# Two bounds from sums of squares on ScalarE, and a new order of steps, in an attention and feed-forward kernel

## The diff under test

The bounds of the first queries' weights (`("q", 0)`) and of the second x row (`("x", 1)`) are no longer the largest magnitude, reduced by VectorE, but the root of a sum of squares: ScalarE squares the 128 x 2048 elements with a small scale and accumulates the sum, and VectorE takes an approximate root by halving the bits. The squares themselves go into the buffer of the probabilities, which is not yet in use; the first `norm` waits for them. The low parts of two pieces of x, `("x", 0, 2)` and `("x", 1, 2)`, move from GpSimd to VectorE. Nearly all steps of the list stand in a new order, in the first, the repeated and the last part; the number of filler matmuls after the first `S` goes from 47 to 63. Of the order only the beginning is shown.

```diff
-    ("fetch", "wo", 0, 3), ("most", "k", 0), ("warm", 11, 0), ("table",), ("warm", 1, 4), ("most", "x", 0, 0), ("most", "x", 0, 1), ("K", 0),
-    ("most", "x", 0, 2), ("bits", "A"), ("most", "q", 0), ("Q", 0, 0), ("consts",), ("bits", "B"), ("most", "v", 0), ("turn", "A"), ("factor", "A"),
-    ("turn", "B"), ("factor", "B"), ("x", 0, 1), ("most", "x", 1), ("rows",), ("Q", 0, 1), ("x", 0, 2), ("K_lo", 0), ("x", 0, 3), ("bits", "C"),
-    ("x", 0, 0), ("Q", 0, 3), ("turn", "C"), ("factor", "C"), ("wv", 0, 0), ("Q", 0, 2), ("warm", 27, 1), ("S", 0, 0), ("warm", 1, 3), ("S", 0, 1),
-    ("warm", 8, 2), ("wv", 0, 1), ("S", 0, 2), ("exp", 0, 1), ("x", 1, 2), ("exp", 0, 0), ("warm", 10, 5), ("S", 0, 3), ("S", 1, 0), ("wq", 0, 0),
-    ("Q_lo", 0, 2), ("most", "o", 0), ("warm", 6, 8), ("inv", 0, 0), ("warm", 1, 7), ("S", 1, 1), ("wk", 0), ("warm", 11, 6), ("x", 1, 3),
-    ("fetch", "wq", 1, 0), ("S", 1, 2), ("exp", 0, 3), ("S", 1, 3), ("Vp", 0, 0), ("warm", 1, 9), ("Q_lo", 0, 1), ("x", 1, 0), ("bits", "D"),
-    ("Vp", 0, 3), ("norm", 0, 0), ("Vp", 0, 2), ("exp", 0, 2), ("exp", 1, 2), ("warm", 9, 10), ("fetch", "wk", 1), ("rest", 0, 0), ("inv", 0, 1),
-    ("exp", 1, 3), ("S", 2, 0), ("wq", 0, 2), ("S", 2, 1), ("norm", 0, 1), ("x", 1, 1), ("wq", 0, 3), ("rest", 0, 1), ("fetch", "wq", 1, 1),
-    ("S", 2, 2), ("exp", 2, 1), ("Vp", 0, 1), ("exp", 1, 1), ("inv", 1, 1), ("most", "k", 1), ("exp", 1, 0), ("inv", 1, 0), ("turn", "D"),
-    ("exp", 2, 0), ("wq", 0, 1), ("fetch", "wq", 1, 2), ("norm", 1, 0), ("fetch", "wq", 1, 3), ("K", 1), ("Q_lo", 0, 0), ("norm", 1, 1), ("S", 2, 3),
-    ("exp", 2, 2), ("factor", "D"), ("exp", 2, 3), ("rest", 1, 1), ("rest", 1, 0), ("S", 3, 0), ("wo", 0, 2), ("wo", 0, 3), ("exp", 3, 0),
...
+    ("fetch", "wo", 0, 3), ("table",), ("most", "x", 0, 2), ("most", "k", 0), ("warm", 11, 0), ("warm", 1, 4), ("most", "x", 0, 0), ("most", "q", 0),
+    ("warm", 2, 3), ("rows",), ("most", "x", 0, 1), ("bits", "A"), ("K", 0), ("turn", "A"), ("bits", "B"), ("factor", "A"), ("Q", 0, 0),
+    ("turn", "B"), ("factor", "B"), ("x", 0, 1), ("consts",), ("most", "v", 0), ("most", "x", 1), ("bits", "C"), ("Q", 0, 1), ("x", 0, 2),
+    ("x", 0, 0), ("Q", 0, 3), ("turn", "C"), ("K_lo", 0), ("x", 0, 3), ("Q", 0, 2), ("warm", 27, 1), ("wv", 0, 0), ("factor", "C"), ("S", 0, 0),
+    ("S", 0, 1), ("warm", 5, 2), ("wv", 0, 1), ("Q_lo", 0, 2), ("S", 0, 2), ("S", 0, 3), ("S", 1, 0), ("exp", 0, 1), ("exp", 0, 0), ("warm", 14, 6),
+    ("S", 1, 1), ("wq", 0, 0), ("exp", 1, 1), ("most", "o", 0), ("inv", 0, 0), ("fetch", "wq", 1, 0), ("Q_lo", 0, 1), ("x", 1, 3), ("wk", 0),
+    ("warm", 1, 7), ("x", 1, 2), ("warm", 12, 5), ("Vp", 0, 2), ("S", 1, 2), ("Vp", 0, 3), ("exp", 0, 3), ("S", 1, 3), ("warm", 12, 8),
+    ("exp", 0, 2), ("fetch", "wk", 1), ("norm", 0, 0), ("warm", 1, 9), ("rest", 0, 0), ("bits", "D"), ("x", 1, 0), ("wq", 0, 2), ("exp", 1, 3),
+    ("Vp", 0, 0), ("inv", 0, 1), ("S", 2, 0), ("S", 2, 1), ("norm", 0, 1), ("warm", 18, 10), ("x", 1, 1), ("rest", 0, 1), ("fetch", "wq", 1, 2),
+    ("exp", 2, 0), ("exp", 1, 2), ("S", 2, 2), ("most", "k", 1), ("Vp", 0, 1), ("turn", "D"), ("inv", 1, 1), ("exp", 1, 0), ("wq", 0, 3),
+    ("inv", 1, 0), ("fetch", "wq", 1, 3), ("wq", 0, 1), ("norm", 1, 0), ("K", 1), ("S", 2, 3), ("exp", 2, 1), ("norm", 1, 1), ("fetch", "wq", 1, 1),
+    ("inv", 2, 0), ("exp", 2, 3), ("wo", 0, 2), ("rest", 1, 0), ("exp", 2, 2), ("factor", "D"), ("rest", 1, 1), ("wo", 0, 3), ("S", 3, 0),
+    ("inv", 2, 1), ("Vp", 0, 6), ("Q", 1, 2), ("most", "q", 1), ("bits", ("qk", 1)), ("norm", 2, 1), ("S", 3, 1), ("norm", 2, 0), ("wo", 0, 0),
...
-FIRST = [("K", 0), ("Q", 0, 0), ("Q", 0, 1), ("Q", 0, 2), ("Q", 0, 3), ("Vp", 0, 0), ("Vp", 0, 2)]
+FIRST = [("K", 0), ("Q", 0, 0), ("Q", 0, 1), ("Q", 0, 2), ("Q", 0, 3), ("Vp", 0, 2), ("Vp", 0, 3)]
 
 
 
@@ -240,6 +240,9 @@
     STAGES["qk", n] = [("q", n), ("k", n)]
     STAGES["ov", n] = [("o", n)] + [("v", m) for m in new_values(n)]
 FIRST_SCALES = {"A": [(0, "k")], "B": [(0, "q")], "C": [(1, "k"), (1, "q")]}
+
+SQUARED = [("q", 0), ("x", 1)]
+SMALL = 2.0 ** -16
 COLUMN = {x: c for c, x in enumerate(x for stage in STAGES.values() for x in stage)}
 STAGE = {x: stage for stage, found in STAGES.items() for x in found}
 NSC = len(COLUMN)
@@ -249,7 +252,7 @@
     return COLUMN[STAGES[stage][0]], COLUMN[STAGES[stage][-1]] + 1
 
 
-ON_DVE = [("wk", 0), ("wq", 0, 1), ("wv", 0, 1), ("x", 0, 0), ("x", 0, 1), ("x", 1, 1), ("x", 1, 3)]
+ON_DVE = [("wk", 0), ("wq", 0, 1), ("wv", 0, 1), ("x", 0, 0), ("x", 0, 1), ("x", 0, 2), ("x", 1, 1), ("x", 1, 2), ("x", 1, 3)]
 
 
 def on_dve(name, key):
@@ -303,6 +306,7 @@
         rowmax = sb("rowmax", [128, NSC])
         xmax = sb("xmax", [128, 3])
         bound = sb("bound", [128, NSC])
+        root = sb("root", [128, NSC])
         rowpower = sb("rowpower", [128, NSC])
         power = sb("power", [128, NSC])
         scale_of = sb("scale_of", [128, NSC])
@@ -406,7 +410,7 @@
                 if not on_dve(name, tuple(key)):
                     count("scaled", name, *key)
             elif name == "most":
-                count("most", *key)
+                count("squares" if tuple(key) in SQUARED else "most", *key)
             elif name == "table":
                 count("table")
             elif name == "bits":
@@ -414,6 +418,8 @@
                     count("most", "x", 0)
                 for kind in signals[name]:
                     count(kind, *key)
+                if any(of in SQUARED for of in STAGES[key[0]]):
+                    count("root", *key)
             elif name == "S":
                 count("S", *key)
                 count("max", *key)
@@ -711,6 +717,9 @@
                     w = 128 * (t % NI + 1)
                     if t:
                         pool.wait_ge(*done(f"turned{q}", t - 1))
+                    else:
+                        for of in SQUARED:
+                            pool.wait_ge(*done("squares", *of))
                     both = p16[:, q, 0:4 * w].rearrange("p (s m n) -> p s m n", s=2, m=2)
                     for m in range(2 - q):
                         made = eng.memset(both[:, :, m, 0:96 - 32 * (2 * q + m)], 0.0)
@@ -767,6 +776,12 @@
                     else:
                         made = eng.activation(hi, raw_of(name, key), ACT.Copy)
                     made.then_inc(sems["hi"], 1)
+                elif name == "most" and key in SQUARED:
+
+                    for piece in most_pieces(*key):
+                        act.wait_ge(*fetched(*piece))
+                    eng.activation(p16[:, SQUARED.index(key), :], most_input(*key), ACT.Square, scale=SMALL,
+                                   accum_out=rowmax[:, COLUMN[key]:COLUMN[key] + 1]).then_inc(sems["squares"], 1)
                 elif name == "table":
                     act.wait_ge(*done("mhalf"))
                     eng.activation(warm[:, :], mhalf[:, :], ACT.Exp).then_inc(sems["table"], 1)
@@ -882,7 +897,7 @@
                                              op1=ALU.subtract).then_inc(sems["bb64_lo"], 1)
                     dve.wait_ge(*done("ident"))
                     eng.tensor_scalar(ones_r[:, :], ident[:, :], 0.0, 1.0, ALU.mult, ALU.add).then_inc(sems["ones_r"], 1)
-                elif name == "most":
+                elif name == "most" and key not in SQUARED:
                     for piece in most_pieces(*key):
                         dve.wait_ge(*done(f"raw{pieces[piece]}", *piece))
                     to = xmax[:, key[2]:key[2] + 1] if len(key) > 2 else rowmax[:, COLUMN[key]:COLUMN[key] + 1]
@@ -897,14 +912,24 @@
                             dve.wait_ge(*done("most", "x", 0, m))
                         eng.tensor_reduce(out=rowmax[:, c0:c0 + 1], in_=xmax[:, :], axis=mybir.AxisListType.X,
                                           op=ALU.max).then_inc(sems["most"], 1)
+                    squared = [COLUMN[of] for of in STAGES[stage] if of in SQUARED]
                     for of in STAGES[stage]:
-                        dve.wait_ge(*done("most", *of))
+                        dve.wait_ge(*done("squares" if of in SQUARED else "most", *of))
                     for c in range(c0, c1):
-                        made = eng.tensor_scalar(bound[:, c:c + 1], rowmax[:, c:c + 1], 2.0 ** -40, None, ALU.max)
+                        least = (2.0 ** -40 * SMALL) ** 2 if c in squared else 2.0 ** -40
+                        made = eng.tensor_scalar(bound[:, c:c + 1], rowmax[:, c:c + 1], least, None, ALU.max)
                     made.then_inc(sems["bound"], 1)
                     dve.wait_ge(*done("bound", stage))
+                    if squared:
+
+                        for c in squared:
+                            made = eng.tensor_scalar(root[:, c:c + 1].bitcast(i32), bound[:, c:c + 1].bitcast(i32), 0.5, float(159 << 22),
+                                                     ALU.mult, ALU.add)
+                        made.then_inc(sems["root"], 1)
+                        dve.wait_ge(*done("root", stage))
```

(71 more changed lines are left out.)

## What the kernel has to compute

```python
# x: (2, 512, 512) float32; 32 query heads, 8 key/value heads, head dimension 128
q, k, v = x @ Wq, x @ Wk, x @ Wv            # 4096, 1024 and 1024 columns
scores  = q @ k.T * 128 ** -0.5             # causal, 4 query heads per key head
out     = softmax(scores) @ v @ Wo
x       = layernorm(x + out)
base    = x @ W_base.T + b_base
weights = sparsemax(x @ W_router.T + b_router)   # 8 experts
h       = x @ lora_A                             # 8 x 16
x       = layernorm(x + base + (h * weights) @ lora_B)
```

## The kernel as it stood

| | |
|---|---|
| median of 3 runs | 680.53 us (679.56 to 681.61) |
| the profiled execution's own time | 681.73 us |
| its span in the profile | 679.9 us |
| TensorE (PE) busy | 666.8 us, 98% |
| VectorE (DVE) busy | 533.5 us, 78% |
| ScalarE (ACT) busy | 413.1 us, 61% |
| GpSimd (POOL) busy | 280.6 us, 41% |
| mean granted TensorE clock | 0.999 |

### Its profile

The page is one execution under the profiler, slowest core; times in us unless marked ns, Lnnn a source line. Parts: engine busy times, 40 slices in busy tenths (PEclk is TensorE's granted clock), DMA queues, the critical chain, the costliest instruction groups (busy, mean ns, idle before and its releaser), DMA issues.

```text
span 679.9 us, 11803 instructions
## 1 busy us (share of the span) xinstructions
PE 666.8 (98%) x3699; PEld 361.0 (53%) x3699; DVE 533.5 (78%) x1707; ACT 413.1 (61%) x1071; POOL 280.6 (41%) x422
## 2 busy tenths in 40 slices
PE   8999999999999999999999999999999999999996
PEld 5654455455555545455555545455555545446675
DVE  5899778866888689876897689876797678789875
ACT  1688665667647765667647765667647665767222
POOL 1787870258005651158005751258005631151231
PEclk9999999999999999999999999999999999999999
DMA  9357376343924275243924376343824244553301
GB/s 299 134 125 155 64 170 125 59 91 76 218 56 87 54 165 129 57 93 70 229 52 91 50 158 130 62 94 71 194 54 90 51 78 94 111 124 76 82 32 77
DMA packets 200783, 71.84 MB, mean 106 GB/s; under 512 B 169744, under 2 KB 192784, under 8 KB 200720
## 3 DMA queue, kind: packets, MB, share of 16 engines
q1 hardware_dynamic: 199376, 70.04, 47.3%
q10 hardware_dynamic: 1344, 1.05, 0.6%
HBM read 27.02 MB, written 2.10 MB: 43 GB/s over the span
## 4 chain that ended last, share of the span: by engine, by line
PE 79%; DVE 6%; DMA 6%; SPq 3%; POOL 2%; issue 2%; ACT 1%; DVEq 0%; ACTq 0%; POOLq 0%
PE bank L1174 20%; PE bank L1125 19%; PE bank L1164 13%; PE bank L1149 11%; PE bank L1137 4%; DMA pT<-p 4%; PE bank L1105 4%; PE bank L1206 3%; SPq L647 2%; PE bank L1108 2%; DMA raw<-in_wq 2%; DVE rowmax L889 2%; DVE p L983 1%; PE bank L1217 1%; DVE pr L963 1%
## 5 line engine op out<-in xcount | busy, mean ns | idle before, releaser
L807 ACT ACTIVATE pr<-pr,mx 128x192 f32<-128x192 f32 (+15 forms) x256 | 131.1, 513 | 72.7 <-DVE mx L963 71.8
L963 DVE CUSTOM_DVE_ANT_0 pr<-bank,mask,back_of 128x32 f32<-128x32 f32 (+15 forms) x256 | 124.2, 495 | 51.8 <-PE bank L1149 51.4
L1125 PE MATMUL bank<-xT,wq 128*128 128x512 f16 x720 | 164.4, 379 | 0.0
L704 POOL TENSOR_SCALAR raw<-raw,scale_of 128x512 f32<-128x512 f32 x74 | 118.1, 1596 | 111.6 <-ACT wq L766 44.2
L816 ACT ACTIVATE p<-pr,ri 128x32 f16<-128x32 f32 (+15 forms) x256 | 118.2, 511 | 64.0 <-DVE ri L974 45.2
L983 DVE SCALAR_TENSOR_TENSOR p<-pr,ri,p 128x32 f16<-128x32 f32 (+15 forms) x256 | 128.4, 544 | 24.6 <-ACT p L816 23.4
L1164 PE MATMUL bank<-pT,v 128*128 128x512 f16 x480 | 122.7, 379 | 2.5 <-DMA pT<-p 2.1
L1149 PE MATMUL bank<-kT,qT 128*128 128x32 f16 (+15 forms) x768 | 120.4, 279 | 0.3
L716 POOL MEMSET p<- 128x192 f16 (+2 forms) x192 | 34.2, 204 | 196.7 <-DMA pT<-p 196.6
L1125 PEld LDWEIGHTS bank<-xT,wq 128*128 128x128 f16 x720 | 70.5, 98 | 82.4
L1149 PEld LDWEIGHTS bank<-kT,qT 128*128 128x128 f16 x768 | 67.4, 98 | 54.3 <-issue 0.9
(11 more groups left out here) (127 smaller groups left out, 757.6 us busy)
## 6 DMA issues: line engine op xcount, KB each, us to landing
raw<-in_wo SPq DMA_DIRECT2D x32, 256.0 KB, 4.0
raw<-in_wq SPq DMA_DIRECT2D x30, 256.0 KB, 3.8
raw<-in_wk SPq DMA_DIRECT2D x8, 256.0 KB, 4.3
raw<-in_wv SPq DMA_DIRECT2D x8, 256.0 KB, 4.2
y<-in_x SPq DMA_DIRECT2D x1, 2048.0 KB, 12.6
pT<-p SPq DMA_TRANSPOSE x128, 3.6
out<-y SPq DMA_DIRECT2D x8, 256.0 KB, 2.0
pT<-in_xT SPq DMA_DIRECT2D x6, 256.0 KB, 7.6
```

What stands on the lines that cost most here:

```text
L704: eng.tensor_scalar(whole, raw_of(name, key), scale[0], None, ALU.mult).then_inc(sems["scaled"], 1)
L807: eng.activation(pr[:, t % 2, h, 0:w], pr[:, t % 2, h, 0:w], ACT.Exp, bias=mx[:, k:k + 1], scale=-1.0, accum_out=rs[:, k:k + 1]).then_inc( ...
L963: eng.tensor_tensor_reduce(out=pr[:, t % 2, h, 0:w], in0=psum("S", t, h)[:, 0:w], in1=mask[:, 0:w], scale=score_scale(t), scalar=BIG, op0= ...
L1125: made = eng.matmul(out, wq[:, g % 2, w, h, c * 128:(c + 1) * 128], xT[:, x, c, b * 512:(b + 1) * 512], start=c == 0 and w + x == 0, stop= ...
```

## Timing with the edit

The kernel needs nearly the same time, 0.44% less.

The kernel took 678.42 us (median of 11 runs, 676.14 to 679.12) beside 680.90 us for the kernel before (11 runs, 679.56 to 681.61). The medians differ by 2.5 us. The ratio, which is taken over all the runs, is 0.9956 (95% interval 0.9944 to 0.9969): 3.0 us faster, between 2.1 and 3.8.

The account below looks back on a forecast made before the run. TensorE was taken to bound the kernel, busy for 667 of 680 us. The terms -0.9 - 0.7 - 1.0 + 1.0 sum to -1.6 us, so 678.9 us from 680.5, range 676.3 to 682.3 us.

Parts of the forecast that it names:

- The wait before the transpose of stage C's scales: Early in the kernel, TensorE's 1.04 us wait for VectorE's second x row reduction mostly goes with ScalarE's square: about -0.9 us.
- The early waits near 57 and 60 us: TensorE's waits of 0.99 and 0.44 us may go as two pieces leave GpSimd for VectorE: -0.7 us, half of them.
- The waits for transposes of the probabilities: Over the rest of the kernel, the new order removes half of 2.1 us of TensorE's waits: -1.0 us.
- The fillers: After the first scores, 63 fillers in place of 47, about 0.06 us each on TensorE: +1.0 us.
- The tail: TensorE's idle time in the last 20 us, 5.6 us, is the dependent end and stays.
- The other side: First softmax delayed, new order opens half-microsecond waits in six places: 683.0 us; slower by over 0.3% given 0.17.

## Review

### Why the prediction was right, and where a term of it was not

The forecast was 1.6 us less: 2.6 us of TensorE's waits that go, minus 1.0 us for added fillers. Measured were 2.5 us less by the medians, and 3.0 (2.1 to 3.8) by the ratio. The main cause is the one it named: TensorE is busy nearly all the time, its needed matmuls are unchanged in number and shape, and the change takes waits out of its order. TensorE's idle time ahead of the tail fell by 4.8 us from the trace of before to that of after, and the spans differ by 4.8 us. The gain comes from two places that add up: with only the beginning changed (squares, pieces of x and first part of the order) the kernel took 679.27 us beside 680.67, and with only the repeated and last part of the order changed 679.28 us, each 1.4 us.

- **The wait before the transpose of stage C's scales, forecast at -0.9 us: right in size.** ScalarE's square of the second x row was over at 18.2 us, and the transpose at 20.79 us waited for nothing (before 1.04 us). The squares put into the old order took 679.91 us beside 680.67 (interval of the ratio 0.9983 to 1.0001). With the second x row's reduction put back on VectorE in the new order the first scores came 1.03 us later, at 27.24 us, and the time was 679.23 us beside the change's 678.42 (1.5 us more by the ratios). The wait need not stand where it was read, though: with that row put back it stood mostly ahead of the first scores (0.74 us), where VectorE's remainder of the queries is late by the same reduction.
- **The early waits near 57 and 60 us, of which the forecast gave half of 1.4 us: about right, as something that varies.** They are absent in after's trace (second unit's first scores at 57.68 us, before 59.38), but an execution with the same first part of the program had 0.72 and 0.72 us there. That the two pieces of x that left GpSimd brought this was not tried alone; GpSimd ended the part that frees the buffers 0.8 us sooner (42.97 us, before 43.78).
- **The waits for transposes of the probabilities, half of 2.1 us: right in kind, small in size.** With only the loop's order changed 1.4 us were won (1.2 by the ratio), where 1.0 had been forecast. In the three traces of the old loop order these waits were 2.1, 2.1 and 0.3 us, in the five of the new one 0.2 us or less. The two with 2.1 us come from executions of 681.73 us (eleven timed runs beside it end at 681.61) and 680.52 us (the longest of twelve), the one with 0.3 us from one of 679.13 us (the shortest of twelve). So the forecast may have read its 2.1 us from an execution that waited more than most, and that all of the 1.4 us is of this kind is likely but not shown.
- **The fillers, forecast at +1.0 us: there as TensorE's time, but this term failed as a price.** The forecast took a filler as a fixed cost because it keeps TensorE busy. As time it was right: the 16 that came in behind the first scores take 0.9 us at 0.056 us each. But with 31 of them left out, 1.7 us by its price, the ratio to before was 0.9951 beside 0.9956, so 0.3 us less, give or take 1.2: TensorE was 1.4 us sooner at the second unit's keys and later than in after by 0.4 us at its first scores, for it then waited 1.1 us for VectorE. That stretch is paced by a chain without TensorE: GpSimd frees a buffer at 43 us, a fetch lands near 47, VectorE reduces it and reaches the queries' remainder near 57. Fillers there stand mostly where waits would stand.
- **What the sum left out: a wait is worth more than its idle time.** TensorE's busy time did not grow, 666.8 us before and 666.6 after, though two fillers ahead of the first keys and 16 behind the first scores were added, about 1.0 us. Matmuls of 512 columns in a row start 0.216 us apart (12 in 2.59 us), while each counts as busy for 0.379 us; so up to 0.16 us of a wait lies hidden under the row ahead of it. With the waits that went about 1.2 us of such time went too, an estimate from 0.2 us less busy time and 1.0 us of fillers. Over the whole span TensorE's idle time fell from 13.1 to 8.5 us; in the traces, then, waits of about 5.8 us went and fillers of 1.0 us came. That the forecast's sum without the fillers, -2.6 us, is close to the 2.5 measured is luck: two of its waits had been halved.
- **The tail, forecast unchanged: right.** TensorE's idle time from 640 us to the end is 5.5 us before and 5.7 after.
- **The other side, new half-microsecond waits in six places, did not come:** from 27 to 640 us TensorE idles 0.6 us in the change's trace, before 4.5 us.

Two bounds of the forecast do not follow from their terms: the waits that it lists are 1.04 + 0.99 + 0.44 + 2.1 = 4.6 us and give, with 1.0 us of fillers, 676.9 us and not 676.3 as the low end, and six waits of half a microsecond give 683.5 us and not 683.0. The median of 678.42 us lies inside with either pair.

How tight the tie of squares and order is, one run shows: with both bounds back on VectorE and the new order kept, the kernel took 685.34 us. TensorE idled 4.15 us behind a reduction of the first queries' weights that now stood ahead of the first x row's last one, and ran the next eight matmuls at a granted clock of 0.50, in 6.27 us in place of 3.65. As it stands, the new order needs the first of the two squares; with the second alone put back on VectorE it took 679.23 us.

### What to carry to other kernels

When one engine is busy nearly all the time, list its waits one by one and price a reordering by those that go; but before a busy stretch is shortened or padded, ask which chain ends it, for a filler or a saved microsecond counts only if that engine paces the stretch. A reduction can go to an engine with idle time, and its worth is then what the first waiter behind it stops waiting, here about 1.0 us of 2.3. When work moves between engines, the queue that it leaves and the one it enters both change what can be waited for behind it; an order made for one assignment can cost far more with another.

### What the runs showed of the hardware that was not expected

- A DMA that landed 0.6 us later put TensorE back by 1.7 us. With the same program to that point, the second unit's first scores started at 57.68 and at 59.40 us in two executions. In the second the last of the fetches was there about 0.6 us later (VectorE's reduction of it began at 47.66 us in place of 47.02), and two pairs of VectorE's rows behind it took 1.41 and 2.01 us in place of 0.97 and 1.11. GpSimd's row beside the slower pair took longer too, 1.53 us in place of 1.17; no run shows why. Nor is it shown that this landing sets the time of an execution: with 31 fillers left out the quickest of five, 676.73 us, had the late landing.
- 4.15 us without matmuls cost 2.62 us more through the clock: the granted clock was 0.50 from 14.6 to 18 us, just behind it, and 1.00 from 21 to 24 us.
- Fillers in a row start 0.056 us apart (13 in 0.73 us, 18 in 1.00 us on the chain of the change). The Trainium skill, "TensorE: Matmul & The Clock Gate", section "Wait — 56ns, not 53.3ns?", gives 55.6 ns for 128 columns at the full clock, and the trace agrees.
- The start of a row and not its busy time tells what TensorE can do: 512 columns start every 0.216 us and are counted as busy for 0.379 us, so that a wait shows up to 0.16 us less idle time than it costs.
